# W in two row halves among the weight tiles, loads placed anew, and the attention mix made transposed

### What is the reference?

```python
q = x @ wq.T + bq;  k = x @ wk.T + bk;  v = x @ wv.T + bv
q2 = heads(q @ wiq.T + biq);  k2 = heads(k @ wik.T + bik);  v2 = heads(v @ wiv.T + biv)
attn = softmax(einsum('hnd,hmd->hnm', q2, k2) / 8 + mask)       # mask is built from the edges
x1 = layernorm(x + einsum('hnm,hmd->hnd', attn, v2) @ wo.T + bo)
h = x1 @ W;  al = h @ a_l;  ar = h @ a_r
e = exp(-leaky_relu(al[src] + ar[dst], 0.1))
h_prime = segment_sum(e * h[dst], src) / (segment_sum(e, src) + 1e-5)
out = layernorm(x1 + elu(h_prime))
```

### What does the change do?

W is loaded in halves of its row blocks (k 0 to 3, then 4 to 7), each in two column halves of 2 KB rows: four units of 1 MB, now behind tiles 12, 13, 21 and 22. GpSimd's products are taken in two lots, 0 to 7 when the first half is there, 8 to 13 when the second is, and go through three buffers in place of two. ScalarE's sums and its loads stand at other places in its list. Tiles 0 to 4 (before: 0 to 2) are loaded and waited for in halves, and one band of tile 2 and 16 rows of x move from ScalarE's to SyncE's queue. The probabilities are divided by their row sums before they are transposed; the mix then gives its output transposed, in pieces of 32 columns of v2, so that the division behind it and the transposes on TensorE fall away. The neighbour sums are made in pieces of 64 output rows.

```diff
-    GAT_W_AFTER = (14, 15, 16, 17)
+    W_UNITS = tuple(range(TILES, TILES + 4))
+    UNITS = (*range(13), W_UNITS[0], 13, W_UNITS[1], *range(14, 22), W_UNITS[2], 22, W_UNITS[3], *range(23, TILES))
...
-    HALVED_LOADS = 3
-
-    LOADS_AT = {0: (5,), 1: (6,), 2: (7,), 3: (8, 9), 4: (10, 11), 5: (12,), 6: (13,), 7: (14,), 9: (15,), 10: (16,),
-                12: (17,), 13: (18,), 14: (19,), 15: (20,), 16: (21, 22), 17: (23,), 18: (24,)}
+    SUMS_AT = {13: (0, 1), 14: (2,), 15: (3, 4), 16: (5,), 17: (6, 7)}
+
+    SCALES_AT = {21: (0,), 22: (2,), 23: (1, 3)}
+
+    MASK_AT = (18, 19, 20, 21)
+
+    HALVED_LOADS = 5
+    X_ROWS = 64
+    SP_MORE = {(2, 0): 2}
+
+    LOADS_AT = {0: (5,), 1: (6,), 2: (7,), 3: (8, 9), 4: (10,), 5: (11,), 6: (12,), 7: (W_UNITS[0], 13),
+                8: (W_UNITS[1],), 9: (14,), 10: (15,), 11: (16,), 12: (17,), 13: (18,), 14: (19, 20), 15: (21,),
+                16: (W_UNITS[2],), 17: (22, W_UNITS[3]), 18: (23,), 19: (24,)}
...
-            cols = slice(TR * g, TR * g + TR)
+            ks = slice(KC // 2 * (g // 2), KC // 2 * (g // 2) + KC // 2)
+            cols = slice(HALF * (g % 2), HALF * (g % 2) + HALF)
...
+            for g in range(2):
                 pool.wait_ge(gat_w_in[g], 64)
-            for turn, (k, side) in enumerate(POOL_SIDES):
...
+            products(range(0, KC))
...
+            for g in range(2, 4):
+                pool.wait_ge(gat_w_in[g], 64)
+            products(range(KC, POOL_TURNS))
...
             exps(2)
             load(act, T_WO + 1, ODD_BANDS)
-            add_up((3,))
             exps(1)
-            add_up((4,))
+            load(act, T_WO + 2, ODD_BANDS)
             exps(3)
-            load(act, T_WO + 2, ODD_BANDS)
-            add_up((5,))
+            load(act, T_WO + 3, ODD_BANDS)
+            evacuate_v2(0)
+            add_up((8, 9, 10))
             evacuate_probsT((0, 2))
-            evacuate_v2(0)
-            load(act, T_WO + 3, ODD_BANDS)
-            add_up((6, 7, 8))
+            add_up((11, 12))
+            evacuate_v2(1)
             evacuate_probsT((1, 3))
-            add_up((9,))
-            evacuate_v2(1)
-            add_up(range(10, POOL_TURNS))
+            add_up((13,))
...
-            def divide_mix(g):
...
+            def scale_probs(b):
+
+                dve.wait_ge(probs_ready, 4 * BANK_ORDER.index(b) + 4)
+                link(nc.vector.reciprocal(col(ROWINV + 4 * b, 4), col(ROWSUM + 4 * b, 4)))
+                heads = probs[:, HEADS_OF[b][0]:HEADS_OF[b][-1] + 1:4, :]
+                inv = col(ROWINV + 4 * b, 4).rearrange("p (h n) -> p h n", n=1)
+                nc.vector.tensor_tensor(heads, heads, inv.to_broadcast([N, 4, N]), ALU.mult
+                                        ).then_inc(probs_scaled, 1)
...
             def mix_heads(g):
+
                 pe.wait_ge(wide_read, g + 1)
-                for hh in (h for h in range(HEADS) if half_of(h) == g):
-                    at = place_of(hh) * HD
-                    last = nc.tensor.matmul(acc[g][0:N, at - g * HALF:at - g * HALF + HD],
-                                            probsT[:, 4 * bank_of(hh) + slot_of(hh), :],
-                                            v2[:, at:at + HD], start=True, stop=True)
-                last.then_inc(mix_psum, 1)
-
-            def transpose_mixed(g):
-                pe.wait_ge(mixed_ready, 2 * g + 2)
-                for k in range(4):
-                    last = nc.tensor.transpose(misc[g][:, k * N:(k + 1) * N],
-                                               mixed[:, (4 * g + k) * P:(4 * g + k + 1) * P],
-                                               ident[0:N, 0:N])
+                for k in range(4 * g, 4 * g + 4):
+                    for a in range(4):
+                        hh = 4 * a + k // 2
+                        at = place_of(hh) * HD + 32 * (k % 2)
+                        last = nc.tensor.matmul(acc[g][32 * a:32 * a + 32, (k % 4) * N:(k % 4 + 1) * N],
+                                                v2[:, at:at + 32],
+                                                probsT[:, 4 * bank_of(hh) + slot_of(hh), :],
+                                                start=True, stop=True)
                 last.then_inc(oT_psum, 1)
...
-            for tile in (T_WIV, T_WIV + 1):
+            for tile in (T_WIV, T_WIV + 1, T_WIV + 2):
                 row_products(tile, 0)
                 row_products(tile, 1)
             transpose_probs((0, 2))
-            row_products(T_WIV + 2, 0)
-            row_products(T_WIV + 2, 1)
+            row_products(T_WIV + 3, 0)
             pe.wait_ge(probsT_ready, 2)
             mix_heads(0)
-            row_products(T_WIV + 3, 0)
+            row_products(T_WIV + 3, 1)
             transpose_probs((1, 3))
-            transpose_mixed(0)
-            row_products(T_WIV + 3, 1)
             pe.wait_ge(oT_ready, 1)
             pe.wait_ge(probsT_ready, 4)
             project(0, 0, (0, 1))
             mix_heads(1)
-            project(1, 0, (0, 1))
-            project(2, 0, (0, 1))
-            project(3, 0, (0,))
-            transpose_mixed(1)
-            project(3, 0, (1,))
+            for t in range(1, TPM):
+                project(t, 0, (0, 1))
             pe.wait_ge(oT_ready, 2)
             for t in range(TPM):
                 project(t, 1, (0, 1))
...
-                    last = nc.tensor.matmul(sums_banks[half][:, k * N:(k + 1) * N], x1_banded[:, c:c + P],
-                                            attention[:, :], start=True, stop=True)
+                    for u in range(0, P, PROJECT_COLS):
+                        last = nc.tensor.matmul(sums_banks[half][u:u + PROJECT_COLS, k * N:(k + 1) * N],
+                                                x1_banded[:, c + u:c + u + PROJECT_COLS],
+                                                attention[:, :], start=True, stop=True)
```

More of the change, by code:

```diff
@@ L171, in build @@
         v2 = v2_mixed[0:N, 0, :]
-        mixed = v2_mixed[0:N, 1, :]
         x_band = scratch[0:N, :]
         junk = scratch
+        junk_a = raw[:, NRAW - 2, 0:F]
+        rooms = (wa_prod[:, 0, :], wa_prod[:, 1, :], scratch[:, :])
         oT = qT
@@ L181, in build @@
         h = v2
-        elu_e = mixed
+        elu_e = v2_mixed[0:N, 1, :]
         elu_r = gat_a_all[0:N, 0, :]
@@ L221, in build @@
             sem("probsT_ready"))
-        mix_psum, mixed_ready, oT_psum, oT_ready = (
-            sem("mix_psum"), sem("mixed_ready"), sem("oT_psum"), sem("oT_ready"))
+        probs_scaled, oT_psum, oT_ready = sem("probs_scaled"), sem("oT_psum"), sem("oT_ready")
         yT_ready, y_psum, var_ready, x1_ready = (
@@ L270, in build @@
         HEADS_OF = [[hh for hh in range(HEADS) if bank_of(hh) == b] for b in range(4)]
-        HEAD_ORDER = [hh for b in BANK_ORDER for hh in HEADS_OF[b]]
         def quarter(t, n):
@@ L300, in load_bands, with half_bands @@
                     queue.dma_start(to, rows[:, :, 256 * a:256 * a + 256]).then_inc(raw_in[slot], 16)
+        def half_bands(tile, j):
+            first = SP_MORE.get((tile, j), 1) + 1
+            return tuple(range(first)), tuple(range(first, 4))
         def load_half(queue, tile, j, bands):
-            rows = wq.rearrange("(A j t b) i -> t j b A i", A=4, j=2, t=TPM, b=32)[tile]
+            rows = STREAM[tile // TPM].rearrange("(A j t b) i -> t j b A i", A=4, j=2, t=TPM, b=32)[tile % TPM]
             for a in bands:
@@ L312, in load_gat_w, with load @@
             gw = gat_w.rearrange("(a k b) n -> a b k n", a=4, k=KC)
-            cols = slice(TR * g, TR * g + TR)
+            ks = slice(KC // 2 * (g // 2), KC // 2 * (g // 2) + KC // 2)
+            cols = slice(HALF * (g % 2), HALF * (g % 2) + HALF)
             for a in bands:
[L315 to L321, removed]
+                queue.dma_start(w_cols[32 * a:32 * a + 32, ks, cols], gw[a, :, ks, cols]).then_inc(gat_w_in[g], 16)
+        def load(queue, unit, bands):
+            if unit < TILES:
+                load_bands(queue, unit, bands)
+            else:
+                load_gat_w(queue, unit - TILES, bands)
         block = ctx.enter_context(nc.Block())
@@ L326, in _ @@
         def _(sp):
-            sp.dma_start(x_nodes[0:N // 2, :], x[0:N // 2, :]).then_inc(x_in, 16)
+            sp.dma_start(x_nodes[0:X_ROWS, :], x[0:X_ROWS, :]).then_inc(x_in, 16)
             for tile in range(HALVED_LOADS):
                 for j in range(2):
-                    load_half(sp, tile, j, EVEN_BANDS)
-            for tile in range(HALVED_LOADS, TILES):
-                load(sp, tile, EVEN_BANDS)
+                    load_half(sp, tile, j, half_bands(tile, j)[0])
+            for unit in UNITS[HALVED_LOADS:]:
+                load(sp, unit, EVEN_BANDS)
             for half in range(2):
@@ L427, in _, with products @@
             pool.wait_ge(gat_a_spread, 2)
-            for g in range(4):
-                pool.wait_ge(gat_w_in[g], 64)
-            for turn, (k, side) in enumerate(POOL_SIDES):
[L431 to L434, removed]
```

(75 more changed lines are left out.)

### What did one profiled run look like?

How to read it: one execution, slowest core, us unless ns; L and a number is a source line. 1 busy time by engine, 2 the same in 40 slices (tenths; PEclk the granted TensorE clock), 3 DMA queues, 4 the chain that set the end, 5 groups by cost and what they waited for, 6 DMA issues and landing times.

```text
span 144.5 us, 3832 instructions
## 1 busy us (share of the span) xinstructions
PE 128.6 (89%) x1558; PEld 115.9 (80%) x1558; DVE 103.5 (72%) x205; ACT 53.6 (37%) x158; POOL 77.1 (53%) x76
## 2 busy tenths in 40 slices
PE   5779949999999699999999787999999999999920
PEld 5768939988899599999999785778789998887810
DVE  0367548799999999479384999987894765745462
ACT  3202120176870810212110469997774300153210
POOL 6998699999101370000009576699999993100010
PEclk9999995999999999999999999999999999999995
DMA  4999999999999999999999999999800000000003
GB/s 113 262 306 312 338 345 347 349 281 346 348 348 350 348 347 350 348 348 347 346 349 348 347 352 346 348 348 346 213 7 5 7 0 0 5 0 0 0 0 109
DMA packets 36178, 34.71 MB, mean 240 GB/s; under 512 B 2984, under 2 KB 35952, under 8 KB 36160
## 3 DMA queue, kind: packets, MB, share of 16 engines
q1 hardware_dynamic: 17920, 17.37, 39.5%
q10 hardware_dynamic: 17696, 16.98, 38.4%
q0 software_dynamic: 544, 0.12, 0.5%
HBM read 34.06 MB, written 0.39 MB: 238 GB/s over the span
## 4 chain that ended last, share of the span: by engine, by line
DMA 28%; PE 25%; issue 14%; DVE 11%; ACTq 10%; ACT 7%; POOLq 0%; POOL 0%; DVEq 0%
DMA raw<-in_L_gnn_wv 9%; DMA raw<-in_L_gnn_wik 9%; PE wide L915 9%; PE misc L1005 8%; DMA raw<-in_L_gnn_wq 8%; DVE wt L623 7%; ACTq L300 5%; ACTq L315 4%; PE acc L901 4%; ACT apart L507 3%; DMA x_nodes<-in_x 3%; PE acc L981 2%; PE acc L1050 1%; ACT late L510 1%; ACT kT L483 1%
## 5 line engine op out<-in xcount | busy, mean ns | idle before, releaser
L623 DVE STREAM_TRANSPOSE wt<-raw 128x1024 f32<-128x1024 f32 x56 | 66.0, 1220 | 17.5 <-DMA raw<-in_L_gnn_wq 6.8
L901 PE MATMUL acc<-xT,wt 128*64 128x96 f32 (+1 forms) x576 | 41.9, 262 | 4.6 <-DVE wt L623 4.6
L901 PEld LDWEIGHTS acc<-xT,wt 128*64 128x64 f32 (+1 forms) x576 | 39.7, 159 | 7.2 <-issue 5.0
L433 POOL TENSOR_TENSOR wa_prod<-gat_w_sb,gat_a_all 128x1024 f32<-128x1024 f32 x14 | 30.4, 2187 | 28.2 <-DMA gat_w_sb<-in_L_gnn_W 22.7
L501 ACT ACTIVATE wa_prod<-wa_prod 128x1024 f32<-128x1024 f32 x14 | 14.8, 1057 | 10.4 <-DVE wt L623 5.5
L915 PE MATMUL wide<-wt,vT 128*96 128x256 f32 x64 | 14.5, 380 | 1.0 <-DVE wt L623 1.0
L901 PE MATMUL acc<-qT,wt 128*64 128x96 f32 (+1 forms) x192 | 13.2, 258 | 1.4 <-ACT q2T L483 1.4
L901 PEld LDWEIGHTS acc<-qT,wt 128*64 128x64 f32 (+1 forms) x192 | 12.6, 155 | 1.9 <-ACT q2T L483 1.6
L915 PEld LDWEIGHTS wide<-wt,vT 128*96 128x96 f32 x64 | 10.1, 163 | 4.1 <-issue 1.1
L901 PE MATMUL acc<-kT,wt 128*64 128x96 f32 (+1 forms) x192 | 13.1, 257 | 0.0
L901 PEld LDWEIGHTS acc<-kT,wt 128*64 128x64 f32 (+1 forms) x192 | 12.7, 155 | 0.2
(11 more groups left out here) (170 smaller groups left out, 158.9 us busy)
## 6 DMA issues: line engine op xcount, KB each, us to landing
raw<-in_L_gnn_wk SPq DMA_DIRECT2D x8, 256.0 KB, 12.7
raw<-in_L_gnn_wk ACTq DMA_DIRECT2D x8, 256.0 KB, 12.0
raw<-in_L_gnn_wiq SPq DMA_DIRECT2D x8, 256.0 KB, 12.3
raw<-in_L_gnn_wiq ACTq DMA_DIRECT2D x8, 256.0 KB, 10.8
raw<-in_L_gnn_wik SPq DMA_DIRECT2D x8, 256.0 KB, 11.0
raw<-in_L_gnn_wik ACTq DMA_DIRECT2D x8, 256.0 KB, 11.4
gat_w_sb<-in_L_gnn_W SPq DMA_DIRECT2D x8, 256.0 KB, 11.8
gat_w_sb<-in_L_gnn_W ACTq DMA_DIRECT2D x8, 256.0 KB, 12.7
```

What stands on the lines that cost most here:

```text
L433: nc.gpsimd.tensor_tensor(wa_prod[:, turn % 2, :], w_cols[:, k, :], gat_a_all[:, side, :], ALU.mult).then_inc(wa_prod_ready, 1)
L623: nc.vector.transpose(o, i).then_inc(wt_ready, 1)
L901: last = nc.tensor.matmul(acc[turn % 2][c:c + cols, j * N:(j + 1) * N], wt[:, slot, at:at + cols], rhs[:, k, :], start=(k == 0), stop=(k = ...
```

### What were the times without the change?

| | before |
|---|---|
| median of three runs (lowest to highest) | 145.78 us (145.38 to 146.26) |
| the profiled execution: its time, its span | 146.3 us, 144.5 us |
| busy: PE / DVE / ACT / POOL | 128.6 / 103.5 / 53.6 / 77.1 us |
| moved | 34.71 MB, mean 240 GB/s |
| one product of W with a on GpSimd | x14, mean 2187 ns |
| one sum of such a product on ScalarE | x14, mean 1057 ns |

### What happened to the run time?

The kernel now needs 9.6% more time.

| | before | after |
|---|---|---|
| median (lowest to highest) | 145.92 us (145.38 to 146.26) | 160.04 us (159.13 to 161.22) |
| ratio to before, 95% interval | | 1.0961 (1.0916 to 1.1006) |
| the profiled execution: time, span | 146.3, 144.5 us | 159.13, 157.4 us |
| busy: PE / DVE / ACT / POOL | 128.6 / 103.5 / 53.6 / 77.1 us | 128.0 / 115.0 / 54.0 / 75.8 us |

The kernel became 9.6% slower. The forecast was 143.2 us, 140.6 to 145.9. Only VectorE's busy time moved much: 11.5 us more, for work that was hardly changed.

A forecast was written before the change was run, and what follows sets the result against it. The stream (347 GB/s) bounds the kernel until about 103 us, then TensorE from the last row products to the projection's end; 1.1 + 1.3 + 0.2 = 2.6 us won gives 143.2 us, 8 in 10 between 140.6 and 145.9.

The forecast's parts named there:

- The bytes stay the same, so the last tile lands when it did.: Load stream, full until about 103 us at 347 GB/s: tile 23 stays the 28th unit, so its landing time is unchanged.
- the sum (1.1 + 1.3 + 0.2 us): Gains: earlier projection start 1.1, second mix and transposes 1.3, neighbour sums in halves and halved early loads 0.2; together 2.6 us.
- The scaling of the probabilities moves to VectorE's slack.: VectorE at tiles 21 to 23: the scaling fits into its slack there; no size of its own given.
- A new chain over GpSimd's second lot and ScalarE's sums lets the projection start at 104.7 us.: Before the projection: products 8 to 13 from 91.1 us, then sums, v2, copies; start about 104.7 against 105.78, 1.1 us won.
- 1.3 us from the second mix and its transposes.: On the path: mix falls from 1.50 us to an estimated 0.7, second transposes (0.55 for the first four) go; 1.3 us.
- The strongest way to slower: gaps on TensorE lower its clock, about 146.6 us.: TensorE gaps of 1.5 to 2.5 us at tiles 22, 23 and before the projection; half-speed matmuls eat the gain; slower overall 0.15.

### Why was the prediction wrong?

The main cause of the slowdown: moving the first eight products of W with a on GpSimd from 76 us to 60 us laid them beside VectorE's building of the mask, and there VectorE waited for GpSimd. Ten small VectorE instructions that had taken 2.49 us took 11.24. With only their operands moved to PSUM, and all else as changed, the kernel took 1.0051 times the time of before in place of 1.0961: 95% of the loss was this one collision (83% by the median of all ten executions). The reverse holds as well: four products of no use, added to the old kernel beside the same mask build, stretched three of its instructions to 2.33 to 2.44 us and made it 2.1% slower (1.3 to 2.9).

Which instructions wait is told by where their operands lie. An addition of two SBUF tiles and a multiplication or cast from SBUF to SBUF waited, up to 2.41 us in place of 0.27. The same instructions with an operand or two moved to PSUM took 0.25 to 0.32 us beside the same products, and the masking of the scores (one input in PSUM, one in SBUF) 233 ns beside GpSimd's work in the old kernel. VectorE's transposes, from SBUF to SBUF with one input, kept their 1220 ns in every run. Where both an input and the output were moved, no run tells which of the two mattered.

The Trainium skill says so in "SBUF — State Buffer", section "Who interferes with whom": VectorE's second pair of SBUF ports is GpSimd's only pair, and whoever comes second waits for the whole instruction; on VectorE's side it concerns copies, casts and tensor_scalar from SBUF to SBUF in modes that use both pairs, and instructions with two SBUF inputs while GpSimd reads SBUF. The trace agrees: three stretched instructions of the mask build ended 0.02 to 0.12 us behind the end of a GpSimd product, and the one product that began while a held scaling of the probabilities still ran took 2.67 us, where the other thirteen took 2.00 to 2.37.

How 8.75 us became 14: tile 16's transposes stand behind the mask build, so TensorE had nothing for 9.16 us. In that idle time its granted clock fell to 0.50, the 1.2 GHz level (0.62 on average from 71 to 83 us); tile 16's matmuls then took 4.15 us in place of 2.86 in the run with both collisions removed. ScalarE waited 9.3 us to evacuate tile 16, and its loads of the second half of W and of tiles 22 and 23 stand behind that; SyncE's queue waited 6.7 us for a raw buffer that VectorE's late transposes had to free. So the stream ran at 227 GB/s from 83 to 99 us. Then the second collision came on top: from 107.45 us VectorE was busy without a break until its copy of the first half of the attention mix ended at 118.91, two held scalings (2.8 us more than usual) among it, and the projection started 0.06 us later, 13.2 us behind the kernel before.

Point by point:

- *The bytes stay the same, so the last tile lands when it did.* Wrong. The bytes stayed, but half of the loads are issued from ScalarE's list, behind evacuations of TensorE's output, and the other half wait for buffers that VectorE's transposes free; the stream starved when both stood still. Even with both collisions removed the stream fell under 50 GB/s only from 106.0 us on, in the kernel before from 104.5 (half-microsecond windows).
- *(A silent step) GpSimd's products move 16 us earlier, and the sum (1.1 + 1.3 + 0.2 us) has no term for what that does to VectorE.* This is the step that failed: the cost was put at nothing without a reason. It was 8.75 us of VectorE's time at the mask build and 9.1 points of the 9.6. The prediction asked only what the second lot waits for and what waits for it, never what VectorE runs from 60 to 80 us.
- *The scaling of the probabilities moves to VectorE's slack.* The same omission, smaller: two of the four scalings meet GpSimd's second lot (products 8 to 13) and took 1.40 and 2.51 us in place of 0.55. With those freed as well the kernel went from 1.0051 to 0.9964 of before, with intervals that just overlap.
- *A new chain over GpSimd's second lot and ScalarE's sums lets the projection start at 104.7 us.* Nearly right, once the collisions are gone: with both removed the second half of W was there at 92.3 us (forecast 91.1), ScalarE's last copies ended at 105.31 and the projection started at 105.41, 0.4 us earlier than before in place of 1.1.
- *1.3 us from the second mix and its transposes.* Right in size: the mix took 0.87 us (forecast 0.7), and with both collisions removed the projection with the mix in it lasted 11.7 us in place of 13.1. It ended at 117.14 us in place of 118.91, 1.8 us earlier, and that profiled execution, the fastest of ten, took 144.28 us in place of 146.3.
- *The strongest way to slower: gaps on TensorE lower its clock, about 146.6 us.* The clock did fall, but as a result of VectorE's waits. After the 9.16 us of idle time the slower matmuls of tile 16 cost 1.3 us; after 2.66 us without work before the projection the granted clock was 0.50 again from 119 to 121 us, and the first part of the projection took 2.83 us in place of 1.54. With both collisions removed TensorE's gap there was 1.4 us and the clock stayed at 1.00.

The old profile had the warning. VectorE's own two products of W with a, 128x1024 with both inputs in SBUF, had a mean of 1706 ns there, beside GpSimd's column sums; in the new kernel, where GpSimd was silent by then, they took 1210.

Left open: freed of both collisions, the change should have brought 2.6 us by the forecast; by the ratio it brought 0.5 (0.36%, and the interval, 0.9918 to 1.0010, includes no gain at all). Executions of that kernel went from 144.28 to 147.19 us, and what makes them differ was not found. The rows of 2 KB in W are not shown to be a reason: with 1 KB rows the ratio was 0.9957 and the stretch of the first half of W stayed at 336 GB/s (332 with 2 KB rows).

### What carries over to other kernels?

Before moving work on GpSimd, list what VectorE runs in the stretch it moves to, and look for instructions with two SBUF inputs or a cast or tensor_scalar from SBUF to SBUF: here they waited for most of a GpSimd product, up to 2.4 us, and the profile books that as VectorE's busy time, not as a wait. A small VectorE instruction whose minimum and maximum differ ninefold (0.27 and 2.41 us here) is the sign of it. Where the collision can't be moved, a free corner of PSUM for an operand of the short instructions can remove it (one input of the additions and scalings, the output of the cast, input and output of tensor_scalar): for the mask build that was worth 9 points of 9.6 by the ratio.

### What did the runs show of the hardware that was not expected?

- A VectorE instruction over 96x4 elements, 0.16 us before, was held for 1.98 us; GpSimd's products took about their usual time (mean 2187 ns before; after, 2208 for ten of them and 2280 for the four into another buffer, the one of 2.67 us beside a scaling among these). The short instruction paid, the long one hardly.
- VectorE's PSUM operands cost little here: tensor_scalar from PSUM to PSUM took 322 ns against 266 from SBUF to SBUF, the addition with one input in PSUM 250 against 255.
- Sixteen matmuls of 96 columns, each with 32 output rows on a quarter of the array, took 0.87 us, where eight of 64 columns with 96 output rows had taken 1.50.
